# Delta-rule layers: VectorE's inversion half steps shifted by three, the block transpose moved back, one copy moved from GpSimd to ScalarE

## The chip, the cores and the metric

The kernel runs on one core of a Trainium2 chip. The metric is device time in microseconds of one whole launch, lower is better. Profiled times come from one execution that the hardware profiler recorded.

## The reference

The reference is a two-layer audio tower on 16 sequences of 256 steps and 128 channels: a convolutional token mixer (after which 254 steps remain), a Mamba layer with external attention, a mixture of eight experts, two Delta-rule layers with a feed-forward block between them, and a second mixture of experts. All of it is float32. Only the Delta-rule layers matter here. Each computes, per head (eight heads of width 64) and per sequence:

```
q, k = softmax(q), softmax(k);  beta = sigmoid(beta)
for each time step t:                  # state W: 64 x 64, W = 0 at the start
    v_new = beta_t * (v_t - W k_t)
    W     = W + outer(v_new, k_t)
    out_t = W q_t
r = r + out @ out_w.T
```

The recurrence is sequential in t. It is computed in chunks of 127 steps, where all `v_new` of a chunk are the solution of one lower triangular system per head; its matrix holds the products of the scaled keys, and the outputs then are matrix products.

## The kernel before, in words

`fast_weights` is one Delta-rule layer and is called twice. It works on one sequence ("batch") b at a time, in two chunks u = 0 and 1. The work is staged: stage b prepares batch b (projections, softmax, the matrices of its triangular systems), inverts the 32-wide diagonal blocks of batch b-1, and substitutes batch b-2 (joins the blocks, solves, carries the state, forms outputs). There are 16 batches, so stages 0 and 1 lack the later parts and stages 16 to 18 the earlier ones; stages 2 to 15 have all three.

Every engine has its own program for a stage, written out by hand in one fixed order, and each instruction waits in that order on semaphores. Nothing is planned at run time: what stands behind a waiting instruction on the same engine waits too.

- VectorE: `maximum` (L2057) and `shift` (L2066) read the projections of k and q from PSUM; ScalarE's `exp` follows; `sums` (L2072), `inverse_sums` (L2078) and `scale_kb` (L2084) turn them into factors. `turn_blocks` (L2100) transposes the inverted blocks that came back through memory, `add_outputs` (L2115) adds a finished batch to `r`, `rest(u)` (L2091) adds TensorE's join to the right hand side, and `mask_qk(u, r)` (L2106) masks the products of q and k out of PSUM; the masks of chunk 1 wait for `sum_qk(1, 1)`, the last of TensorE's stage.
- VectorE's inversion: `go_on(start, stop)` issues half steps, 62 for a batch. Half step 2j multiplies (L2133, into lane_p), half step 2j+1 adds (L2126, into lane_x). Each waits for the one before. They stand between the other instructions and in long rows.
- GpSimd: scales k and q rows by the factors (L1667, L1669, L1673) and copies the unit matrix into lane_x (L1677) to begin the next batch's inversion.
- ScalarE: the exponentials (L1951) and the copies out of PSUM: the below blocks (L2008), the turned matrices (L1956), the corners (L1983), the solutions (L1977), the matrices a_t (L1962), the state (L2026), v (L1971), outputs (L1991).
- TensorE: projections (L1708), `project_out` (L1900), the turns (L1731), `below_blocks` (L1777) after the block transpose, `corner_blocks` (L1793), `solve_first` (L1807), `join_rest` (L1820), `solve_second` (L1832), `sum_a` (L1746), `sum_qk` (L1762) and the outputs, interleaved by hand.
- SyncE moves blocks through memory. a_t goes out (L1613) and comes back as lane_a (L1621), one batch per partition lane, for the inversion. When the last half step is done, lane_x goes out (L1629) and comes back as x_rows (L1637), for the block transpose, and as x_t (L1641).

VectorE's stage before begins with `maximum("k", 0)` and `go_on(0, 1)` and ends so:

```
rest(1)
go_on(46, 57)
mask_qk(0, 0)
go_on(57, 58)
mask_qk(0, 1)
go_on(58, 2 * BLOCK - 2)
mask_qk(1, 0)
mask_qk(1, 1)
```

Of the kernel before, what the change touches and what calls it, by code (L numbers as in the profile page):

```python
# [20 lines left out]
ALU = mybir.AluOpType  # L21
# [1465 lines left out]
def fast_weights(k, layer, weights, loaded, n_loaded):  # L1487
# [26 lines left out]
    BLOCK = 32  # L1514
    NB = 128 // BLOCK
    LANES_OF = NB * LANES * NH
    with ExitStack() as ctx:
# [129 lines left out]
        @block.gpsimd  # L1647
        def _(pool):
            for u in chunks:
                for t in (k_rows[u], q_rows[u], rhs[u]):  # L1650
                    pool.memset(t[:, :, :], 0.0)  # L1651
            for t in (*kb_first, kb_last):
                pool.memset(t[:, :, :], 0.0)
            pool.memset(state[:, :, :, :], 0.0)
            pool.memset(x_t[:, :, :, :, :], 0.0).then_inc(cleared, 1)  # L1655
            pool.wait_ge(cleared, 1)
            pool.wait_ge(loaded, n_loaded)
            wide = lambda ap: ap.to_broadcast([C, NH, D])

            def stage(b, par, prepares, inverts, substitutes):  # L1660
                if not prepares:
                    return
                c = b * 2
                for u in chunks:
                    pool.wait_ge(s["kb_scale"], c + u + 1)
                    kb = kb_last if u else kb_first[b % 3]
                    pool.tensor_tensor(kb[0:C], k_rows[u][0:C], wide(kb_scale[u][:, :, :]), ALU.mult)\  # L1667
                        .then_inc(s["kb"], 1)
                    pool.tensor_tensor(k_rows[u][0:C], k_rows[u][0:C], wide(total["k"][u][:, :, :]),  # L1669
                                       ALU.mult).then_inc(s["rows_k"], 1)  # L1670
                for u in chunks:
                    pool.wait_ge(s["recip_q"], c + u + 1)
                    pool.tensor_tensor(q_rows[u][0:C], q_rows[u][0:C], wide(total["q"][u][:, :, :]), ALU.mult)\  # L1673
                        .then_inc(s["rows_q"], 1)
                pool.wait_ge(cleared, 1)
                pool.wait_ge(s["x_out"], max(b - 1, 0) * 32)
                pool.tensor_copy(lane_x[par][:, :, :].rearrange("p c i -> p (c i)"), unit).then_inc(s["unit"], 1)  # L1677

            stages(pool, stage)
# [262 lines left out]
        def _(act):  # L1942
            load_exp_ln(act)

            def stage(b, par, prepares, inverts, substitutes):
                c = b * 2

# [56 lines left out]
                exp("k", 1, k_rows[1])  # L2004
                if substitutes:
                    act.wait_ge(s["below_sum"], batches)
                    for g in (0, 2):
                        ins = act.activation(below[rows_of(g + 1)], blocks(bank[rows_of(g + 1), BELOW, :]), ACT.Copy)  # L2008
                    ins.then_inc(s["below"], 1)
                exp("q", 0, q_rows[0])  # L2010
# [6 lines left out]
                exp("q", 1, q_rows[1])  # L2017
# [11 lines left out]
                outputs(0)  # L2029
                copy_v(1)  # L2030
# [9 lines left out]
        def _(dve):  # L2040
# [4 lines left out]
            def stage(b, par, prepares, inverts, substitutes):  # L2045
# [71 lines left out]
                def go_on(start, stop):  # L2117

                    for half_step in range(start, stop) if inverts else ():
                        j, adds = divmod(half_step, 2)  # L2120
                        shape = [2 * LANES_OF, j // 2 + 1, BLOCK - 1 - j]
                        below = lane_x[1 - par][:, 0:shape[1], j + 1:BLOCK]
                        p = lane_p[1 - par][:, 0:shape[1] * shape[2]].rearrange("p (c i) -> p c i", c=shape[1])
                        if adds:
                            dve.wait_ge(product[j], b)
                            dve.tensor_tensor(below, below, p, ALU.add).then_inc(inverted[j], 1)  # L2126
                            continue
                        if j == 0:
                            dve.wait_ge(s["a_in"], b * 32)
                            dve.wait_ge(s["unit"], b)  # L2130
                        else:
                            dve.wait_ge(inverted[j - 1], b)
                        dve.tensor_tensor(p, lane_a[1 - par][:, j:j + 1, j + 1:BLOCK].to_broadcast(shape),  # L2133
                                          lane_x[1 - par][:, 0:shape[1], j:j + 1].to_broadcast(shape), ALU.mult)\
                            .then_inc(product[j], 1)

                maximum("k", 0)
                go_on(0, 1)
                shift("k", 0)
                go_on(1, 2)  # L2140
                maximum("k", 1)
                go_on(2, 3)
                shift("k", 1)
                go_on(3, 4)
# [4 lines left out]
                go_on(4, 5)  # L2149
                sums("k", 0)  # L2150
                go_on(5, 6)
# [4 lines left out]
                go_on(6, 7)  # L2156
                scale_kb(0)
                maximum("q", 0)
                turn_blocks()
                shift("q", 0)  # L2160
                sums("k", 1)
                go_on(7, 8)
                inverse_sums("k", 1)
                go_on(8, 9)
                scale_kb(1)
                maximum("q", 1)
                add_outputs()
                shift("q", 1)
                go_on(9, 15)
                sums("q", 0)  # L2170
                go_on(15, 16)
                inverse_sums("q", 0)
                go_on(16, 24)
                rest(0)
                go_on(24, 28)
                sums("q", 1)
                go_on(28, 29)
                inverse_sums("q", 1)
                go_on(29, 46)
                rest(1)  # L2180
                go_on(46, 57)
                mask_qk(0, 0)
                go_on(57, 58)
                mask_qk(0, 1)
                go_on(58, 2 * BLOCK - 2)
                mask_qk(1, 0)
                mask_qk(1, 1)

# [254 lines left out]
```

## Time and profile before

| | |
|---|---|
| time, median of 3 runs | 2874.54 us (2865.54 to 2876.14) |
| the profiled execution | 2867.19 us, span 2865.4 us |
| busy: PE (TensorE) | 2356.6 us, 82% |
| busy: DVE (VectorE) | 1958.1 us, 68% |
| busy: ACT (ScalarE) | 1220.0 us, 43% |
| busy: POOL (GpSimd) | 649.2 us, 23% |
| inversion half steps | L2126 298.8 us and L2133 271.9 us, 992 of each |
| granted TensorE clock, mean | 0.888 |

Shares are of the whole span, of which the Delta-rule layers are two stretches. In a timeline a row gives the start in us from the span's beginning, the duration, the engine, the line, the operation and the tiles (written <- read); a bracket at the end says how long the engine stood idle before it and what ended that. A granted clock of 1.00 is 2.4 GHz, 0.50 is 1.2 GHz.

### The profile page before, as it was taken

What the parts mean: (1) busy time and instruction counts of PE and PEld (TensorE: products, weight loads), DVE (VectorE), ACT (ScalarE), POOL (GpSimd) and SP (SyncE); (2) the same over time, 40 slices, a digit from 0 to 9 for tenths busy, and PEclk for the clock granted to TensorE, in tenths of its full rate; (3) what the DMA queues carried; (4) which work ended last, traced back from release to release, by engine and by line L of the source; (5) the groups of instructions that cost most, each with busy time, mean ns of one, the idle gap of its engine ahead of it and who ended that gap; (6) DMA issues with size and microseconds to landing.
All of it is one profiled execution on the core that took longest, in us unless ns stands there. A gap on an engine that the chain in (4) does not pass through costs nothing. (4 is left out here: it accounts for less than half of the span.)

```text
span 2865.4 us, 42730 instructions
## 1 busy us (share of the span) xinstructions
PE 2356.6 (82%) x15914; PEld 1378.4 (48%) x15914; DVE 1958.1 (68%) x4395; ACT 1220.0 (43%) x1981; POOL 649.2 (23%) x612
## 2 busy tenths in 40 slices
PE   5757777777766999996899899869599999986698
PEld 2232222222224444433677777654377777764443
DVE  2346888888855777765888888822588888872332
ACT  4555555555552222234444444425244444433332
POOL 0004776666640000002111112100211221110000
PEclk9887998989887999997899899879789999987699
DMA  1000000000010000000222222210022222221000
GB/s 36 0 10 1 0 0 1 0 0 0 1 45 0 1 0 0 1 28 14 51 48 48 45 50 51 46 27 0 23 47 49 52 46 46 46 46 29 1 0 30
DMA packets 280813, 65.82 MB, mean 23 GB/s; under 512 B 272968, under 2 KB 274464, under 8 KB 280224
## 3 DMA queue, kind: packets, MB, share of 16 engines
q1 hardware_dynamic: 280608, 63.09, 11.0%
q8 instruction: 128, 2.10, 0.3%
q14 instruction: 77, 0.63, 0.1%
HBM read 44.20 MB, written 18.86 MB: 22 GB/s over the span
## 5 line engine op out<-in xcount | busy, mean ns | idle before, releaser
L949 POOL TENSOR_TENSOR ma_hc<-ma_state,ma_c 128x508 f32<-128x508 f32 x256 | 298.5, 1183 | 247.3 <-DVE ma_state L1048 143.8
L2126 DVE TENSOR_TENSOR fw_lane_x<-fw_lane_x,fw_lane_p 128x126 f32<-128x126 f32 (+22 forms) x992 | 298.8, 301 | 25.7
L2133 DVE TENSOR_TENSOR fw_lane_p<-fw_lane_a,fw_lane_x 128x126 f32<-128x126 f32 (+22 forms) x992 | 271.9, 274 | 31.8 <-DMA fw_lane_a<-fw_a_dram 6.3
L838 PE MATMUL ma_ps_y<-ma_hc,const 128*128 128x508 f32 x480 | 261.6, 673 | 14.8 <-POOL ma_hc L949 5.1
L1048 DVE TENSOR_TENSOR_SCAN ma_state<-ma_da,ma_ps_dbx 128x510 f32<-128x510 f32 x176 | 214.1, 1216 | 84.9 <-ACT ma_da L921 54.1
L1148 ACT ACTIVATE ex_sig<-ex_gate,ex_gate_scaled 128x508 f32<-128x508 f32 x128 | 87.5, 683 | 271.8 <-PE ex_gate L1118 271.8
L838 PEld LDWEIGHTS ma_ps_y<-ma_hc,const 128*128 128x128 f32 x480 | 98.7, 215 | 154.2 <-issue 116.5
L1977 ACT ACTIVATE fw_u_new<-fw_p 64x512 f32<-64x512 f32 x128 | 75.6, 590 | 213.7 <-PE fw_p L1832 176.5
L1708 PE MATMUL fw_p<-fw_w,xn 128*127 128x512 f32 (+1 forms) x384 | 141.8, 514 | 29.4 <-POOL fw_x_t L1655 21.0
L1651 POOL MEMSET fw_k_rows<- 128x512 f32 x4 | 2.1, 524 | 666.0 <-POOLq L81 666.0
L1667 POOL TENSOR_TENSOR fw_kb_first<-fw_k_rows,fw_kb_scale 127x512 f32<-127x512 f32 x32 | 33.3, 1042 | 498.8 <-DVE fw_kb_scale L2084 498.8
L1109 PE MATMUL ex_total<-ex_weighted,ex_down 128*128 128x508 f32 x256 | 130.7, 592 | 10.8 <-DVE ex_weighted L1173 10.8
L1162 DVE SCALAR_TENSOR_TENSOR ex_gelu<-ex_gate,ex_bias,ex_sig 128x508 f32<-128x508 f32 x128 | 95.6, 747 | 64.1 <-ACT ex_sig L1148 64.1
L921 ACT ACTIVATE ma_da<-ma_dt,ma_a 128x508 f32<-128x508 f32 x176 | 124.1, 710 | 33.3 <-DVE ma_dt L995 33.2
L1118 PE MATMUL ex_gate<-xn,ex_gate_up 128*128 128x508 f32 x256 | 131.8, 596 | 5.1 <-PEq L81 5.1
L1122 PE MATMUL ex_up<-xn,ex_gate_up 128*128 128x508 f32 x256 | 130.8, 593 | 0.0
L1673 POOL TENSOR_TENSOR fw_q_rows<-fw_q_rows,fw_total_q 127x512 f32<-127x512 f32 x64 | 66.7, 1043 | 260.3 <-DVE fw_total_q L2078 260.1
L1042 DVE TENSOR_TENSOR ma_ps_dbx<-ma_ps_b,ma_dtx 128x508 f32<-128x508 f32 x176 | 118.4, 673 | 6.5 <-PE ma_ps_b L816 6.2
L2091 DVE TENSOR_TENSOR fw_rhs<-fw_rhs,fw_p 64x512 f32<-64x512 f32 x64 | 44.3, 692 | 102.0 <-PE fw_p L1820 101.9
L2008 ACT ACTIVATE fw_below<-fw_p 32x512 f32<-32x512 f32 x64 | 37.6, 588 | 178.8 <-PE fw_p L1777 178.5
L1951 ACT ACTIVATE fw_k_rows<-fw_k_rows 127x512 f32<-127x512 f32 x64 | 40.3, 630 | 170.8 <-DVE fw_k_rows L2066 170.8
L2305 DVE TENSOR_TENSOR ex_weighted<-ex_relu,ex_weight 128x508 f32<-128x508 f32 x64 | 43.7, 683 | 100.2 <-ACT ex_relu L2292 100.2
(316 smaller groups left out, 5228.6 us busy)
## 6 DMA issues: line engine op xcount, KB each, us to landing
fw_lane_a<-fw_a_dram SPq DMA_DIRECT2D x64, 256.0 KB, 3.8
fw_a_dram<-fw_a_t SPq DMA_DIRECT2D x128, 64.0 KB, 1.9
fw_x_dram<-fw_lane_x SPq DMA_DIRECT2D x64, 128.0 KB, 2.9
fw_x_rows<-fw_x_dram SPq DMA_DIRECT2D x128, 64.0 KB, 2.2
fw_x_t<-fw_x_dram SPq DMA_DIRECT2D x128, 64.0 KB, 2.2
x_in<-in_x SPq DMA_DIRECT2D x4, 512.0 KB
ex_gate_up<-in_gate_up SPq DMA_DIRECT2D x1, 2048.0 KB
out<-h SPq DMA_DIRECT2D x1, 2032.0 KB, 6.2
```

The source lines that it names most:

```text
L838: pe.matmul(y_sum[h][:, 0:W2], k.ident, hc[(2 * n + h) % 8][:, :], start=n <= 1 and n - 1 in (-1, *PAIRED), stop=n == DS - 1)\
L921: act.activation(decay[:, :, 1:L + 1], two(dt[u][h][:, :]), ACT.Exp, scale=a[:, h, n:n + 1]).then_inc(s["da"], 1)
L949: pool.tensor_tensor(two(hc[m % 8][:, :]), state[m % 4][:, :, 1:L + 1], two(c_kept[n % 2][:, :]), ALU.mult).then_inc(s["hc"], 1)
L1042: dve.tensor_tensor(dbx[h][:, :, 1:L + 1], two(b_all[:, 0:W2]), two(dtx[u][h][:, :]), ALU.mult).then_inc(s["dbx"], 1)
L1048: dve.tensor_tensor_scan(line(state[m % 4][:, :, :]), line(decay), line(driven), 0.0, ALU.mult, ALU.add).then_inc(s["scan"], 1)
L1109: pe.matmul(total[:, 0:W2], down[:, e, j, :], weighted[n % 2][:, :], start=False, stop=n == NHF - 1).then_inc(s["downed"], 1)
L1118: pe.matmul(gate[j][:, 0:W2], gate_up[:, e, j * H:(j + 1) * H], x, start=True, stop=True).then_inc(s["gated"], 1)
L1122: pe.matmul(up[j][:, 0:W2], gate_up[:, e, I0 + j * H:I0 + (j + 1) * H], x, start=True, stop=True).then_inc(s["upped"], 1)
L1162: dve.scalar_tensor_tensor(gelu[j][:, :], gate[j][:, 0:W2], bias[:, e, j:j + 1], sig[j][:, :], ALU.add, ALU.mult).then_inc(s["gelu"], 1)
L1708: pe.matmul(bank[0:C, bk, u * NH:u * NH + n] if name == "beta" else bank[0:C, bk, 0:n], chunk_of(b, u), w[:, at:at + n], start=True, stop= ...
L2126: dve.tensor_tensor(below, below, p, ALU.add).then_inc(inverted[j], 1)
L2133: dve.tensor_tensor(p, lane_a[1 - par][:, j:j + 1, j + 1:BLOCK].to_broadcast(shape), lane_x[1 - par][:, 0:shape[1], j:j + 1].to_broadcast( ...
```

## The change

Five edits, all in `fast_weights`:

1. VectorE's half steps are shifted by three: stage b runs half steps 3 to 61 of batch b-1, and half steps 0 to 2 of batch b itself between and behind its last three masks. All of batch b-1's half steps now stand ahead of the four masks.
2. `turn_blocks` moves from behind `maximum("q", 0)` to behind `shift("q", 1)`; the sums of k 1, the shifts and the maximum of q stand ahead of it.
3. The sums and reciprocals of q, both chunks, move ahead of half step 11; before, those of chunk 1 stood behind `rest(0)`. `add_outputs` moves behind the first sum of q.
4. The copy of the unit matrix into lane_x moves from GpSimd to ScalarE, where it stands between the first outputs and the copy of v of chunk 1. GpSimd is left with the six scalings of a stage.
5. ScalarE's two exponentials of q move ahead of the copies of the below blocks.

TensorE's and SyncE's programs are not changed.

```diff
@@ -1672,9 +1672,6 @@
         pool.wait_ge(s["recip_q"], c + u + 1)
         pool.tensor_tensor(q_rows[u][0:C], q_rows[u][0:C], wide(total["q"][u][:, :, :]), ALU.mult)\
             .then_inc(s["rows_q"], 1)
-    pool.wait_ge(cleared, 1)
-    pool.wait_ge(s["x_out"], max(b - 1, 0) * 32)
-    pool.tensor_copy(lane_x[par][:, :, :].rearrange("p c i -> p (c i)"), unit).then_inc(s["unit"], 1)

 stages(pool, stage)

@@ -1941,9 +1938,16 @@
         @block.scalar
         def _(act):
 load_exp_ln(act)
+act.wait_ge(loaded, n_loaded)

 def stage(b, par, prepares, inverts, substitutes):
     c = b * 2
+
+    def start_lanes():
+        if prepares:
+            act.wait_ge(s["x_out"], max(b - 1, 0) * 32)
+            act.activation(lane_x[par][:, :, :].rearrange("p c i -> p (c i)"), unit, ACT.Copy)\
+                .then_inc(s["unit"], 1)

     def exp(name, u, rows):
         if prepares:
@@ -2002,19 +2006,19 @@
         act.activation(beta[:, :, :, 0], bank[0:C, BETA, 0:LANES * NH].rearrange("p (u h) -> p u h", u=LANES),
                        ACT.Exp, scale=-1.0).then_inc(s["beta_exp"], 1)
     exp("k", 1, k_rows[1])
+    exp("q", 0, q_rows[0])
+    exp("q", 1, q_rows[1])
     if substitutes:
         act.wait_ge(s["below_sum"], batches)
         for g in (0, 2):
             ins = act.activation(below[rows_of(g + 1)], blocks(bank[rows_of(g + 1), BELOW, :]), ACT.Copy)
         ins.then_inc(s["below"], 1)
-    exp("q", 0, q_rows[0])
     copy_v(0)
     turned("kb", 0, TURN_KB[0], kb_t[0])
     turned("k", 0, TURN_K[0], k_t_first)
     corner(0, "corner_upper")
     turned("k", 1, TURN_K[1], k_t_last[b % 3])
     corner(2, "corner_lower")
-    exp("q", 1, q_rows[1])
     turned("kb", 1, TURN_KB[1], kb_t[1])
     solved(0, 0)
     copy_a(0)
@@ -2027,6 +2031,7 @@
                            bank[half(r), SOLVE, 0:NP * D].rearrange("p (n d) -> p n d", n=NP), ACT.Copy)\
                 .then_inc(s["state"], 1)
     outputs(0)
+    start_lanes()
     copy_v(1)
     turned("q", 0, TURN_Q[0], q_t_first)
     solved(1, 0)
@@ -2114,77 +2119,82 @@
             dve.wait_ge(s["projected"], b - 2)
             dve.tensor_tensor(r_at, bank[:, PROJECT, 0:L], r_at, ALU.add).then_inc(s["added"], 1)

-    def go_on(start, stop):
-
-        for half_step in range(start, stop) if inverts else ():
+    def steps(batch, start, stop):
+
+        lanes = batch % 2
+        for half_step in range(start, stop):
             j, adds = divmod(half_step, 2)
             shape = [2 * LANES_OF, j // 2 + 1, BLOCK - 1 - j]
-            below = lane_x[1 - par][:, 0:shape[1], j + 1:BLOCK]
-            p = lane_p[1 - par][:, 0:shape[1] * shape[2]].rearrange("p (c i) -> p c i", c=shape[1])
+            below = lane_x[lanes][:, 0:shape[1], j + 1:BLOCK]
+            p = lane_p[lanes][:, 0:shape[1] * shape[2]].rearrange("p (c i) -> p c i", c=shape[1])
             if adds:
-                dve.wait_ge(product[j], b)
+                dve.wait_ge(product[j], batch + 1)
                 dve.tensor_tensor(below, below, p, ALU.add).then_inc(inverted[j], 1)
                 continue
             if j == 0:
-                dve.wait_ge(s["a_in"], b * 32)
-                dve.wait_ge(s["unit"], b)
+                dve.wait_ge(s["a_in"], (batch + 1) * 32)
+                dve.wait_ge(s["unit"], batch + 1)
             else:
-                dve.wait_ge(inverted[j - 1], b)
-            dve.tensor_tensor(p, lane_a[1 - par][:, j:j + 1, j + 1:BLOCK].to_broadcast(shape),
-                              lane_x[1 - par][:, 0:shape[1], j:j + 1].to_broadcast(shape), ALU.mult)\
+                dve.wait_ge(inverted[j - 1], batch + 1)
+            dve.tensor_tensor(p, lane_a[lanes][:, j:j + 1, j + 1:BLOCK].to_broadcast(shape),
+                              lane_x[lanes][:, 0:shape[1], j:j + 1].to_broadcast(shape), ALU.mult)\
                 .then_inc(product[j], 1)

+    def go_on(start, stop):
+        if inverts:
+            steps(b - 1, start, stop)
+
+    def begin(start, stop):
+        if prepares:
+            steps(b, start, stop)
+
     maximum("k", 0)
-    go_on(0, 1)
+    go_on(3, 4)
     shift("k", 0)
-    go_on(1, 2)
+    go_on(4, 5)
     maximum("k", 1)
-    go_on(2, 3)
+    go_on(5, 6)
     shift("k", 1)
-    go_on(3, 4)
+    go_on(6, 7)
     if prepares:
         dve.wait_ge(s["beta_exp"], b + 1)
         dve.tensor_scalar(beta[:, :, :, :], beta[:, :, :, :], 1.0, None, ALU.add)\
             .then_inc(s["beta_one"], 1)
-    go_on(4, 5)
+    go_on(7, 8)
     sums("k", 0)
-    go_on(5, 6)
+    go_on(8, 9)
     if prepares:
         dve.wait_ge(s["beta_one"], b + 1)
         dve.reciprocal(beta[:, :, :, :], beta[:, :, :, :]).then_inc(s["beta"], 1)
     inverse_sums("k", 0)
-    go_on(6, 7)
+    go_on(9, 10)
     scale_kb(0)
     maximum("q", 0)
+    sums("k", 1)
+    shift("q", 0)
+    inverse_sums("k", 1)
+    maximum("q", 1)
+    scale_kb(1)
+    shift("q", 1)
     turn_blocks()
-    shift("q", 0)
-    sums("k", 1)
-    go_on(7, 8)
-    inverse_sums("k", 1)
-    go_on(8, 9)
-    scale_kb(1)
-    maximum("q", 1)
+    sums("q", 0)
     add_outputs()
-    shift("q", 1)
-    go_on(9, 15)
-    sums("q", 0)
-    go_on(15, 16)
     inverse_sums("q", 0)
-    go_on(16, 24)
+    sums("q", 1)
+    go_on(10, 11)
+    inverse_sums("q", 1)
+    go_on(11, 30)
     rest(0)
-    go_on(24, 28)
-    sums("q", 1)
-    go_on(28, 29)
-    inverse_sums("q", 1)
-    go_on(29, 46)
+    go_on(30, 56)
     rest(1)
-    go_on(46, 57)
+    go_on(56, 2 * BLOCK - 2)
     mask_qk(0, 0)
-    go_on(57, 58)
     mask_qk(0, 1)
-    go_on(58, 2 * BLOCK - 2)
+    begin(0, 1)
     mask_qk(1, 0)
+    begin(1, 2)
     mask_qk(1, 1)
+    begin(2, 3)

 stages(dve, stage)
 stage(B + 2, 0, False, False, False)
```

## Rows read from the trace of the kernel before

**Rows 1.** Windows: length, busy us (instructions) by engine, granted clock, DMA share, GB/s.
```profile
1372.17:1817.20 445.03, 410.48 (x5194) 325.19 (x5193) 385.90 (x1170) 202.61 (x351) 88.24 (x91) 0.90 0.26 48
2079.61:2524.86 445.25, 408.35 (x5194) 323.40 (x5193) 385.91 (x1170) 202.23 (x351) 88.24 (x91) 0.91 0.26 48
1540.70:1574.69 33.99, 31.58 (x401) 25.03 (x400) 29.70 (x92) 15.67 (x27) 6.79 (x7) 0.90 0.27 48
1548.70:1555.70 7.00, 6.31 (x92) 5.46 (x91) 6.69 (x20) 6.27 (x11) 3.08 (x3) 0.51 0.01 4
```

**Rows 2.** VectorE timeline, one stage: start, us, line, operation, tiles, idle before.
```profile
1540.70 0.68 DVE L2057 TENSOR_REDUCE fw_top_k<-fw_p 127x8 f32<-127x512 f32 x1
...
1546.61 0.71 DVE L2100 STREAM_TRANSPOSE fw_x_turned<-fw_x_rows 128x512 f32<-128x512 f32 x1 [0.92 <-DMA fw_x_rows<-fw_x_dram]
...
1549.52 0.41 DVE L2115 TENSOR_TENSOR r<-fw_p,r 128x254 f32<-128x254 f32 x1
...
1550.44 0.78 DVE L2126 TENSOR_TENSOR fw_lane_x<-fw_lane_x,fw_lane_p 128x81 f32<-128x81 f32 x1
...
1557.99 0.69 DVE L2091 TENSOR_TENSOR fw_rhs<-fw_rhs,fw_p 64x512 f32<-64x512 f32 x1 [1.31 <-PE fw_p L1820]
...
1567.70 0.69 DVE L2091 TENSOR_TENSOR fw_rhs<-fw_rhs,fw_p 64x512 f32<-64x512 f32 x1 [0.43 <-PE fw_p L1820]
...
1573.49 1.28 DVE L2106 TENSOR_TENSOR fw_qk<-fw_p,fw_masks 128x512 f32<-128x512 f32 x2
...
1574.69 0.68 DVE L2057 TENSOR_REDUCE fw_top_k<-fw_p 127x8 f32<-127x512 f32 x1
```

**Rows 3.** TensorE timeline of the same stage.
```profile
1547.43 1.20 PE L1777 MATMUL fw_p<-fw_x_turned,fw_a_t 32*32 32x32 f32 x64 [0.44 <-issue]
...
1550.08 1.92 PE L1793 MATMUL fw_p<-fw_x_t,fw_below 32*32 32x32 f32 x64 [0.69 <-DVE r L2115]
...
1556.81 1.14 PE L1820 MATMUL fw_p<-fw_u_new,fw_a_t 64*64 64x64 f32 x16
...
1571.87 1.16 PE L1762 MATMUL fw_p<-fw_q_t_last,fw_kb_t 64*128 64x128 f32 x16
```

**Rows 4.** GpSimd and VectorE timelines, one GpSimd scaling and its neighbours.
```profile
1553.61 1.04 POOL L1673 TENSOR_TENSOR fw_q_rows<-fw_q_rows,fw_total_q 127x512 f32<-127x512 f32 x1 [2.49 <-DVE fw_total_q L2078]
...
1553.77 1.02 DVE L2126 TENSOR_TENSOR fw_lane_x<-fw_lane_x,fw_lane_p 128x115 f32<-128x115 f32 x1
...
1554.82 0.27 DVE L2133 TENSOR_TENSOR fw_lane_p<-fw_lane_a,fw_lane_x 128x110 f32<-128x110 f32 x1
```

**Rows 5.** VectorE timeline, a layer's first stages, then its last.
```profile
1343.37 0.19 DVE L2133 TENSOR_TENSOR fw_lane_p<-fw_lane_a,fw_lane_x 128x31 f32<-128x31 f32 x1 [3.19 <-DMA fw_lane_a<-fw_a_dram]
...
1343.48 0.69 DVE L2066 TENSOR_TENSOR fw_k_rows<-fw_p,fw_top_k 127x512 f32<-127x512 f32 x1
...
1844.32 0.69 DVE L2091 TENSOR_TENSOR fw_rhs<-fw_rhs,fw_p 64x512 f32<-64x512 f32 x1 [0.43 <-PE fw_p L1820]
...
1857.39 0.71 DVE L2100 STREAM_TRANSPOSE fw_x_turned<-fw_x_rows 128x512 f32<-128x512 f32 x1 [4.49 <-DMA fw_x_rows<-fw_x_dram]
```

**Rows 6.** VectorE timeline, two stages whose block transpose came late.
```profile
1581.94 0.71 DVE L2100 STREAM_TRANSPOSE fw_x_turned<-fw_x_rows 128x512 f32<-128x512 f32 x1 [2.26 <-DMA fw_x_rows<-fw_x_dram]
...
1611.27 0.68 DVE L2057 TENSOR_REDUCE fw_top_k<-fw_p 127x8 f32<-127x512 f32 x1
...
1619.12 0.71 DVE L2100 STREAM_TRANSPOSE fw_x_turned<-fw_x_rows 128x512 f32<-128x512 f32 x1 [2.86 <-DMA fw_x_rows<-fw_x_dram]
...
1630.25 0.69 DVE L2091 TENSOR_TENSOR fw_rhs<-fw_rhs,fw_p 64x512 f32<-64x512 f32 x1 [1.06 <-PE fw_p L1820]
```

**Rows 7.** ScalarE timeline, the copy of v.
```profile
1563.92 0.60 ACT L1971 ACTIVATE fw_rhs<-fw_p 127x512 f32<-127x512 f32 x1 [0.61 <-PE fw_p L1855]
```

**Rows 8.** Costliest groups of the page: count, busy us, mean ns, idle before.
```profile
L2126 DVE TENSOR_TENSOR fw_lane_x<-fw_lane_x,fw_lane_p 128x126 f32<-128x126 f32 (+22 forms) x992 | 298.8, 301 | 25.7
```

**Rows 9.** SyncE timeline, the load of lane_a.
```profile
1565.14 1.13 SPq L1621 DMA_DIRECT2D fw_lane_a<-fw_a_dram  x2
```

## The prediction

> **What bounds the kernel now.** I read the windows first, then VectorE's timeline through one steady batch, then TensorE's, ScalarE's and SyncE's beside it. The two Delta-rule layers run 16 stages each (one batch prepared per stage); stages 2 to 15 carry all three parts (softmax of batch b, inversion of b-1, substitution of b-2), and 13 of these took 445.03 us in one layer and 445.25 us in the other [rows 1], so 34.24 us a stage. In the stage from 1540.70 to 1574.69 VectorE was busy 29.70 of 33.99 us and TensorE 31.58: neither is plainly the bound, so the order of the waits decides. I call the start of a stage T0 (maximum of k), the two additions of `rest` R0 and R1, and the block transpose X. VectorE's rows [rows 2] give T0 1540.70, X 1546.61 after 0.92 us idle for a DMA, R0 1557.99 after 1.31 us idle for TensorE, R1 1567.70 after 0.43 us idle for TensorE, next T0 1574.69. So the stage is
>
> 5.91 (T0 to X) + 11.38 (X to R0) + 9.71 (R0 to R1) + 6.99 (R1 to T0) = 33.99.
>
> The reader is to see that the middle two legs end in waits for TensorE (L1820), which VectorE can't shorten by having less to do. X to R0 is a chain: X releases the below blocks on TensorE at 1547.43, they release ScalarE's copies, these the corner blocks at 1550.08, and from there TensorE runs without a gap to the join at 1556.81, which ends at 1557.95 [rows 3]. R0 to R1 is TensorE's own queue again. After R1 TensorE works through to `sum_qk(1)`, 1571.87 to 1573.03 [rows 3], and the two masks that need it start at 1573.49 [rows 2]: only 0.46 us of VectorE's lateness lies in that leg. The loop is therefore: X, TensorE's chain, R0, TensorE's chain, R1, TensorE's chain, the last masks, T0, VectorE's work before X.
>
> TensorE's granted clock is 0.51 over 1548.70 to 1555.70 and 0.90 over the stage [rows 1]: after it stood waiting for X it runs the corner blocks, the turns and the first solve at 1.2 GHz.
>
> **The change part by part.**
>
> *R1 to T0.* Now the last masks wait on VectorE's own half steps. After the change the six half steps 56 to 61 and the first two masks stand ahead of them: 0.7 (R1 itself) + 1.4 (under 0.25 apiece, being narrower than the 0.27 of [rows 4]) + 1.2 + 0.1 = 3.4 us after R1, while `sum_qk(1)` ends 1573.03 - 1567.70 = 5.33 after R1. So a new wait of 2 us appears there, and the leg is 5.33 + 0.05 + two masks at 0.60 (1.28 us for two [rows 2]) + two begun half steps between and behind them at 0.11 (a narrow half step among other work, 1343.37 to 1343.48 [rows 5]) = 6.80, against 6.99: -0.19.
>
> *T0 to X.* Without its DMA wait X would have started at 1545.69, 4.99 after T0. The inversion now ends 2.1 us after R1, 4.7 before T0; the way from its end through both DMAs to X took 7.1 (from just before the masks, 1573.49 less one stage of 33.99, to 1546.61). The rows would be there 2.4 after T0: the wait of 0.92 goes for good. But X is put behind seven more operations: sum of k 1, shift of q 0, a reciprocal, maximum of q 1, a scaling of 8 columns, shift of q 1. What stood from X to the half step behind that second shift took 1550.44 - 1546.61 = 3.83 [rows 2]; less X's own 0.64, the output addition's 0.33 (0.41 long, overlapped) and two half steps' 0.24, that is 2.6. The seven half steps interleaved before it are 3 to 9 instead of 0 to 6, a little wider: +0.1. So X starts 4.99 + 2.6 + 0.1 = 7.65 after T0, against 5.91 in this stage.
>
> *X to R0.* None of TensorE's instructions here changes. ScalarE's two exponentials of q leave the stretch, but with TensorE at the lower clock it runs gapless from corner to join, so nothing is gained; at the full clock up to 1.2, two activations of 0.60 [rows 7]. TensorE waits 1.7 us longer for X than the stage shown [rows 3], so the lower clock comes at least as surely. Two stages of this very trace show what a late X does, since there the DMA made it late [rows 6]: X at 1581.94, 7.25 after T0, and the stage took 1611.27 - 1574.69 = 36.58 (X to R0 then 36.58 - 7.25 - 9.71 - 6.99 = 12.63); X at 1619.12, 7.85 after T0, and R0 came 11.13 later at 1630.25. I take 11.6, ends 11.1 and 12.65. VectorE's arrival at R0 doesn't decide: 15.06 of work before (17.29 less both waits), plus sum and reciprocal of q 1 (0.7), six half steps at 0.33, less three at 0.11, makes 17.4 after T0, and TensorE delivers at 18.8 or later.
>
> *R0 to R1.* TensorE's order is the same: 9.71. ScalarE gets the lane copy ahead of the copy of v, which starts at 1563.92 after waiting 0.61 for TensorE [rows 7]; one 512-column activation, 0.60 by the same row, fits that gap. I take +0.03, ends 0 and 0.6. VectorE has 26 half steps there, at 0.301 each [rows 8] with 0.03 between them 8.6, and R0's 0.7: at most 9.3 of 9.71.
>
> *The begun half steps* need lane_a. SyncE issues it from 1565.14 to 1566.27 [rows 9]; at half of the 7.1 us that two DMA hops took to X it has landed by 1569.8 (estimate), 2.1 after R1; the first begun step comes 3.3 after R1. No wait, but only 1.2 us to spare.
>
> *GpSimd.* One half step took 1.02 us, to the end of a GpSimd scaling beside it that had begun 0.16 earlier, and its neighbour of nearly the same width 0.27 [rows 4]: 0.7 lost per collision. Moving the scalings under sums, shifts and maxima, and the copy to ScalarE, may free about 1 us of VectorE (0 to 2) per stage. It lies in front of waits for TensorE and is worth nothing here. The Trainium skill ("SBUF — State Buffer", Who interferes with whom) says that a VectorE instruction with two SBUF inputs and a GpSimd instruction that reads SBUF exclude each other whole; the 1.02 agrees, and a sum that took VectorE as the bound would book this 1 us as gain.
>
> *Steady stage after:* 7.65 + 11.6 + 9.74 + 6.80 = 35.79, against 34.24: +1.55. Times 28 stages: +43.
>
> *Edges.* In stage 16 nothing is prepared, and X waits for the DMAs: R1 1844.32, X 1857.39, 13.07 [rows 5]. After, the inversion ends 2.1 to 2.5 after R1 and X comes 7.1 later: -3.6. In stage 17 the ten half steps 46 to 55 at 0.301 [rows 8], now before R1, drop out: about -2.8. Per layer -6.4, in all -13. In front, half step 0 of batch 0 waits 3.19 us for lane_a, to 1343.37 [rows 5]; it then stands ahead of two masks and a maximum (about 2.0 with the half steps), of which stage 1 gives back some 0.5: +1.5 per layer, +3 in all.
>
> Sum: +43 - 13 + 3 = +33. The profiled execution took 2867.19 (span 2865.4), so 2900 by its own time; the median of the runs shown is 2874.54, 7 higher, two of the three near 2875. I put the time between both footings: 2903.
>
> **Rivals.**
> 1. *VectorE is the bound after all* (faster). All idle time goes: 33.99 - 0.92 - 1.31 - 0.43, less 1 of collisions, is 30.3 a stage, 28 x (30.3 - 34.24) - 10 = -120, about 2750. For it: VectorE at 29.70 of 33.99. Against it: R0 and R1 end in waits for TensorE, and every leg above holds without VectorE's work. A partial form (TensorE fast enough that VectorE's 17.4 sets R0) gives 17.4 + 9.74 + 6.80 = 33.94 a stage, -8 - 10: about 2853. Together 0.14.
> 2. *No change.* X to R0 falls by ScalarE's 1.2, from 11.6 to 10.4, because the clock rises sooner: stage 34.59, +10 - 10, so 2867 to 2875 by the two footings. For it: the clock's fall isn't the same in every stage (0.90 and 0.91 are means [rows 1]). Against: TensorE now waits longer. With smaller shifts of the same kind up to 2888: 0.20.
> 3. *Lower clock longer* (slower still): the below blocks and the first sum fall into it as well, as in the 36.58 us stage. Stage 7.65 + 12.65 + 9.74 + 6.80 = 36.84: +73 - 10 = +63, about 2937. For it: more idle time per stage. Against: the other late stage needed 11.13. The Trainium skill ("TensorE: Matmul & The Clock Gate", HAM oscillation) describes waits between bursts that put the array back to half its clock each time; the 0.51 above agrees, and by that rule alone every stage would fall, which is this rival's side. 0.10.
> 4. *lane_a late at the begun step.* It decides once lane_a lands over 1.2 us later than estimated; each further us adds 1 us to a stage, since two masks and T0 stand behind it: at 1 us, +28 on the forecast, 2931. 0.06.
>
> The forecast itself has 0.50; its own range is 2889 to 2925. About 0.5% (14 us) is what a measurement of this kernel can tell from no change. Range for 8 in 10: 2866 to 2934. Slower 0.66 (forecast and rivals 3 and 4), same 0.20, faster 0.14.
>
> **What would show it.** Right: X without a DMA wait, 7.5 to 7.8 after T0; R0 with a wait of over 1 us for TensorE; a new wait of about 2 us at the third mask (L2106) for TensorE; a steady stage of 35 to 37 us; TensorE idle over 1.5 us before the below blocks; hardly any half step of 1 us. Wrong: R0 without a wait, or X to R0 near 10, or a stage below 34.3; then it is the leg from X to R0 that I mis-sized. A wait at the first half step between the masks would be rival 4.

## The result, and the profile after

The changed kernel takes 2905.28 us (median of 4 runs, 2902.42 to 2907.01) against 2870.04 for the kernel before in the same comparison (4 runs): ratio 1.0123, 95% interval 1.0103 to 1.0143. It is slower by 35 us; +33 was forecast, as 2903. The profiled execution of the changed kernel took 2902.42 (span 2900.6), 35.23 more than that of the kernel before.

The change moves line numbers: `maximum` is now L2062, `rest` L2096, the block transpose L2105, the masks L2111, the half steps L2132 (add) and L2139 (multiply), below, corner, first solve and join of TensorE L1774, L1790, L1804 and L1817.

The windows of the kernel after, read as [rows 1] (length, busy us by engine, granted clock, DMA share, GB/s). First the 13 steady stages of each layer, then two neighbouring stages, then in each of these two the stretches from below blocks to corner blocks, corner blocks to first solve, and first solve to join:

```profile
1371.22:1837.73 466.51, 420.81 (x5194) 335.15 (x5194) 376.42 (x1170) 211.47 (x364) 80.20 (x78) 0.88 0.25 46
2095.25:2561.35 466.10, 420.23 (x5194) 334.73 (x5194) 376.23 (x1170) 211.46 (x364) 80.20 (x78) 0.88 0.25 46
1551.02:1586.20 35.18, 31.73 (x402) 25.20 (x401) 28.93 (x91) 16.27 (x28) 6.17 (x6) 0.90 0.25 47
1586.20:1622.69 36.49, 33.03 (x402) 26.46 (x401) 28.95 (x92) 16.27 (x28) 6.17 (x6) 0.86 0.25 45
1559.39:1562.19 2.80, 2.52 (x68) 2.08 (x69) 2.77 (x8) 1.25 (x3) 2.28 (x3) 0.62 0.03 6
1562.19:1565.94 3.75, 3.75 (x73) 3.35 (x73) 3.41 (x11) 2.82 (x6) 0.56 (x1) 0.50 0.00 0
1565.94:1568.53 2.59, 2.59 (x33) 2.40 (x33) 2.08 (x8) 1.65 (x3) 0.00 (x0) 0.81 0.00 0
1594.58:1597.83 3.25, 2.96 (x69) 2.53 (x70) 3.22 (x8) 1.26 (x3) 2.73 (x3) 0.50 0.02 5
1597.83:1601.58 3.75, 3.75 (x73) 3.36 (x73) 3.34 (x13) 2.81 (x6) 0.11 (x1) 0.50 0.00 0
1601.58:1605.01 3.43, 3.43 (x33) 3.19 (x32) 1.69 (x6) 1.64 (x3) 0.00 (x0) 0.58 0.02 5
```

The reader is to see that VectorE got less to do (376.42 us busy against 385.90 in [rows 1]) while the 13 stages grew from 445.03 to 466.51: 35.9 us a stage. Stages of 35.18 and 36.49 alternate, and they differ in the granted clock between below blocks and join.

VectorE's timeline of the kernel after: the front of a layer, two stages, the tail of the layer. These answer to [rows 2, 4 and 5].

```profile
1341.08 0.19 DVE L2139 TENSOR_TENSOR fw_lane_p<-fw_lane_a,fw_lane_x 128x31 f32<-128x31 f32 x1 [4.57 <-DMA fw_lane_a<-fw_a_dram]
...
1551.02 0.68 DVE L2062 TENSOR_REDUCE fw_top_k<-fw_p 127x8 f32<-127x512 f32 x1
...
1558.59 0.70 DVE L2105 STREAM_TRANSPOSE fw_x_turned<-fw_x_rows 128x512 f32<-128x512 f32 x1
...
1561.82 1.04 DVE L2139 TENSOR_TENSOR fw_lane_p<-fw_lane_a,fw_lane_x 128x100 f32<-128x100 f32 x1
...
1569.71 0.69 DVE L2096 TENSOR_TENSOR fw_rhs<-fw_rhs,fw_p 64x512 f32<-64x512 f32 x1 [1.45 <-PE fw_p L1817]
...
1579.42 0.69 DVE L2096 TENSOR_TENSOR fw_rhs<-fw_rhs,fw_p 64x512 f32<-64x512 f32 x1 [1.16 <-PE fw_p L1817]
...
1582.72 0.18 DVE L2139 TENSOR_TENSOR fw_lane_p<-fw_lane_a,fw_lane_x 128x31 f32<-128x31 f32 x1
1584.80 0.69 DVE L2111 TENSOR_TENSOR fw_qk<-fw_p,fw_masks 128x512 f32<-128x512 f32 x1 [1.90 <-PE fw_p L1759]
...
1586.20 0.68 DVE L2062 TENSOR_REDUCE fw_top_k<-fw_p 127x8 f32<-127x512 f32 x1
...
1593.78 0.70 DVE L2105 STREAM_TRANSPOSE fw_x_turned<-fw_x_rows 128x512 f32<-128x512 f32 x1
...
1606.19 0.69 DVE L2096 TENSOR_TENSOR fw_rhs<-fw_rhs,fw_p 64x512 f32<-64x512 f32 x1 [2.75 <-PE fw_p L1817]
...
1866.13 0.69 DVE L2096 TENSOR_TENSOR fw_rhs<-fw_rhs,fw_p 64x512 f32<-64x512 f32 x1 [1.15 <-PE fw_p L1817]
1875.69 0.71 DVE L2105 STREAM_TRANSPOSE fw_x_turned<-fw_x_rows 128x512 f32<-128x512 f32 x1 [0.89 <-DMA fw_x_rows<-fw_x_dram]
```

From these rows the first stage is 7.57 (T0 to X) + 11.12 (X to R0) + 9.71 (R0 to R1) + 6.78 (R1 to T0) = 35.18, the second 7.58 + 12.41 up to R0. The transpose has no wait in front of it any more; in these two stages all waits of VectorE are for TensorE, at R0, R1 and the third mask.

TensorE's timeline of the same two stages, as [rows 3]:

```profile
1559.39 1.47 PE L1774 MATMUL fw_p<-fw_x_turned,fw_a_t 32*32 32x32 f32 x64 [2.01 <-issue]
1562.19 1.92 PE L1790 MATMUL fw_p<-fw_x_t,fw_below 32*32 32x32 f32 x64 [0.28 <-issue]
...
1568.53 1.14 PE L1817 MATMUL fw_p<-fw_u_new,fw_a_t 64*64 64x64 f32 x16
...
1594.58 1.92 PE L1774 MATMUL fw_p<-fw_x_turned,fw_a_t 32*32 32x32 f32 x64 [2.01 <-issue]
1597.83 1.92 PE L1790 MATMUL fw_p<-fw_x_t,fw_below 32*32 32x32 f32 x64 [0.28 <-issue]
```

Before, it stood idle 0.44 us ahead of the below blocks; now it is 2.01. In the second stage the below blocks already run at half the clock (1.92 us), and from the first solve to the join the granted clock is 0.58 against 0.81.

### The profile page after: what moved, and what is told of

Read it like the earlier page. It is cut to its first block and busy times, and to the rows that moved or that the text cites. A ratio compares the mean times of both kernels' runs of the same rounds, so it can differ in the third digit from the quotient of the medians.

```text
span 2900.6 us, 42700 instructions
## 1 busy us (share of the span) xinstructions
PE 2378.0 (82%) x15914; PEld 1394.9 (48%) x15914; DVE 1934.4 (67%) x4395; ACT 1240.9 (43%) x2013; POOL 629.2 (22%) x580
## 5 line engine op out<-in xcount | busy, mean ns | idle before, releaser
L2139 DVE TENSOR_TENSOR fw_lane_p<-fw_lane_a,fw_lane_x 128x126 f32<-128x126 f32 (+22 forms) x992 | 289.1, 291 | 37.7 <-DMA fw_lane_a<-fw_a_dram 10.0
L2132 DVE TENSOR_TENSOR fw_lane_x<-fw_lane_x,fw_lane_p 128x126 f32<-128x126 f32 (+22 forms) x992 | 251.5, 254 | 27.8
L2096 DVE TENSOR_TENSOR fw_rhs<-fw_rhs,fw_p 64x512 f32<-64x512 f32 x64 | 44.2, 691 | 145.0 <-PE fw_p L1817 145.0
L2111 DVE TENSOR_TENSOR fw_qk<-fw_p,fw_masks 128x512 f32<-128x512 f32 x128 | 85.1, 686 | 68.0 <-PE fw_p L1759 67.1
L1705 PEld LDWEIGHTS fw_p<-fw_w,xn 128*127 128x127 f32 x384 | 64.5, 202 | 102.2 <-issue 72.1
```

The source lines that it names most:

```text
L1705: pe.matmul(bank[0:C, bk, u * NH:u * NH + n] if name == "beta" else bank[0:C, bk, 0:n], chunk_of(b, u), w[:, at:at + n], start=True, stop= ...
L2139: dve.tensor_tensor(p, lane_a[lanes][:, j:j + 1, j + 1:BLOCK].to_broadcast(shape), lane_x[lanes][:, 0:shape[1], j:j + 1].to_broadcast(shap ...
```

## The experiments

Means below are over the 26 steady stages of both layers (stages 2 to 14). For the kernel before the legs are 6.33, 11.23, 9.70 and 6.98, in sum 34.24; after the change 7.58, 11.80, 9.71 and 6.78, in sum 35.87. Outside the two layers, where the code is the same, the profiled executions differ by up to 12 us (1678 to 1690), so times of two comparisons a few us apart aren't told apart; stages and legs are.

**Two parts alone, and two undone.** These four ran together; the kernel before took 2864.09 beside them.

The late transpose alone, on the kernel before:

```diff
 maximum("q", 0)
-turn_blocks()
 shift("q", 0)
...
 shift("q", 1)
+turn_blocks()
 go_on(9, 15)
```

> The kernel before with one edit: the block transpose behind the second shift of q. Leg theory (the loop runs through the transpose and TensorE): T0 to X grows from 6.3 to about 8.2, the other legs stay (11.6, 9.7, 7.0), a steady stage near 36.5 against 34.24 and no gain at the edges: about +60 us, 2930. Rival (VectorE is the bound, the late transpose only takes its DMA wait away): the 0.9 us wait goes, a stage near 33.3, about -25 us, 2845.

Measured: 2959.82, ratio 1.0342 (1.0310 to 1.0374), +96. The sign is that of the loop of waits; VectorE did the same work. The size is above what was expected: X came 8.4 us after T0, since nine half steps and the output addition stand ahead of it here, and X to R0 took 12.31 in the mean, near the long form of [rows 6] in nearly every stage: the lower clock is there from the below blocks on (1.92 us, against 1.20 in [rows 3]). VectorE's and TensorE's rows of one stage of it:

```profile
1566.05 0.70 DVE L2100 STREAM_TRANSPOSE fw_x_turned<-fw_x_rows 128x512 f32<-128x512 f32 x1
...
1578.41 0.69 DVE L2091 TENSOR_TENSOR fw_rhs<-fw_rhs,fw_p 64x512 f32<-64x512 f32 x1 [3.61 <-PE fw_p L1820]
```

```profile
1566.85 1.92 PE L1777 MATMUL fw_p<-fw_x_turned,fw_a_t 32*32 32x32 f32 x64 [2.92 <-issue]
```

The half steps alone (edit 1), each piece between three half steps on, with the transpose and the sums of q where they were:

```diff
-go_on(0, 1)
+go_on(3, 4)
...
-go_on(46, 57)
+go_on(49, 2 * BLOCK - 2)
 mask_qk(0, 0)
-go_on(57, 58)
 mask_qk(0, 1)
-go_on(58, 2 * BLOCK - 2)
+begin(0, 1)
 mask_qk(1, 0)
+begin(1, 2)
 mask_qk(1, 1)
+begin(2, 3)
```

> The kernel before with one edit: the half steps shifted by three, all of a batch's ahead of the masks, the next batch's first three among the masks; the transpose stays where it was. Leg theory: X at about 5.1 after T0 without a wait, but TensorE is held by the first turn until about 6.4; R0 about 16.8 after T0, R1 9.7 later, T0 6.8 later, a stage near 33.3, with the edges -13 and +3: about -36 us, 2834. Rival (the new wait of the masks for TensorE is what made the changed kernel slower): a stage of 35 or more, slower than before.

Measured: 2827.92, ratio 0.9879 (0.9850 to 0.9908), -36: this part alone beats both kernels. Legs 5.04, 10.86, 9.70, 6.78: 32.38. That the difference is just the -36 expected is in part luck: the stage is 0.9 shorter than expected, since R0 comes 15.9 after T0 and not 16.8, which is -52 for 28 stages, and the edges gave -2 and not -10. The two layers of the profiled execution are 51 us shorter, but it took 7 us more outside them, and the median of the runs is 5 above it. One stage of it, VectorE:

```profile
1573.28 0.70 DVE L2100 STREAM_TRANSPOSE fw_x_turned<-fw_x_rows 128x512 f32<-128x512 f32 x1
...
1583.83 0.69 DVE L2091 TENSOR_TENSOR fw_rhs<-fw_rhs,fw_p 64x512 f32<-64x512 f32 x1 [0.29 <-PE fw_p L1820]
```

The waits of VectorE in the steady stages of one layer (from 1380 to 1790), in the kernel before and then with edit 1 alone (1374 to 1795); columns are the sum, the count and the longest:

```profile
DVE fw_rhs L2091 <- PE fw_p L1820: 19.2, 23, 2.6
DVE fw_x_turned L2100 <- DMA fw_x_rows<-fw_x_dram: 16.0, 12, 2.9
```

```profile
DVE fw_rhs L2091 <- PE fw_p L1820: 14.9, 26, 1.3
DVE fw_top_k L2057 <- PE fw_p L1708: 0.2, 1, 0.2
```

The DMA wait ahead of the transpose, 16.0 us in 12 stages, is gone, and X comes 1.3 us earlier on average; the earlier X also shortens the next leg (10.86 against 11.23): the below blocks follow TensorE's first turn without a gap, at 6.3 after T0, and in the stage shown the granted clock from them to the join is 1.00, where in most stages before it was 0.63 to 0.65.

The change with its transpose put back behind the first maximum of q:

```diff
 maximum("q", 0)
+turn_blocks()
 sums("k", 1)
...
 shift("q", 1)
-turn_blocks()
 sums("q", 0)
```

> The changed kernel with one edit undone: the transpose stands behind the first maximum of q again. Leg theory: X at 5.1, the below blocks at 6.4, but ScalarE's copies of them stand behind the second exponential of q and start only near 9.0 after T0 (they start at 9.9 in the changed kernel), so R0 comes only some 0.8 us sooner: a stage near 35.1, about 2884. If the place of the transpose alone were the whole cost (rival): a stage near 33.8, about 2850.

Measured: 2862.57, ratio 0.9994 (0.9982 to 1.0006). It gives back 43 us, 21 more than expected, and its stage of 34.22 is nearer to the rival's 33.8 than to 35.1; yet with the same early X as edit 1 alone it is 35 us behind it. VectorE's rows, and TensorE's corner blocks of the same stage:

```profile
1544.49 0.68 DVE L2062 TENSOR_REDUCE fw_top_k<-fw_p 127x8 f32<-127x512 f32 x1
...
1549.49 0.70 DVE L2105 STREAM_TRANSPOSE fw_x_turned<-fw_x_rows 128x512 f32<-128x512 f32 x1
...
1562.08 0.69 DVE L2096 TENSOR_TENSOR fw_rhs<-fw_rhs,fw_p 64x512 f32<-64x512 f32 x1
...
1571.62 0.69 DVE L2096 TENSOR_TENSOR fw_rhs<-fw_rhs,fw_p 64x512 f32<-64x512 f32 x1 [0.97 <-PE fw_p L1817]
```

```profile
1554.72 1.20 PE L1790 MATMUL fw_p<-fw_x_t,fw_below 32*32 32x32 f32 x64 [2.13 <-ACT fw_below L2014]
```

R0 has no wait: VectorE itself arrives there 17.59 us after T0, since both sums of q and the half steps up to 29 stand ahead of it. This holds in 18 of the 26 stages; in the other eight R0 waits for TensorE. The expectation had ScalarE's copies of the below blocks right (they start 8.94 after T0) and the rest of the leg wrong: it took TensorE to be as slow behind them as in the changed kernel and left VectorE's arrival out. In those 18 stages the corner blocks ran in 1.20, and the join ended 15.7 or 17.2 after T0.

So VectorE's lateness is only one part of the 35 us. By the ends of the join alone R0 would have come 17.0 after T0 in the mean (an estimate from the 26 stages), against 15.9 in edit 1 alone, where ScalarE's copies start at 7.55, and 17.85 as measured. About half of the loss thus lies in TensorE's chain, whose corner blocks wait longer for ScalarE's copies since edit 5 puts the exponentials ahead of them, and half in VectorE's arrival, which edit 3 makes late. Edit 3 or 5 without the other, on the kernel of edit 1, was not tried.

That kernel with the exponentials of q put back as well, both right behind the copies of the below blocks (before, the second one stood further back, behind the corner copies, so this is not quite edit 5 undone):

```diff
 exp("k", 1, k_rows[1])
-exp("q", 0, q_rows[0])
-exp("q", 1, q_rows[1])
 if substitutes:
...
+exp("q", 0, q_rows[0])
+exp("q", 1, q_rows[1])
 copy_v(0)
```

> The changed kernel with two edits undone: the transpose behind the first maximum of q, and both exponentials of q behind the copies of the below blocks. Leg theory: below blocks at 6.4, corner blocks at 9.1, R0 at 17.3 after T0, where VectorE arrives at the same time; a stage near 33.8, with the edges about -22 us against before, 2848. Rival (the shifted half steps or the moved copy carry the loss): a stage of 35 or more.

Measured: 2888.09, ratio 1.0080 (1.0050 to 1.0109), 26 us slower than with edit 5 where faster was expected: a miss in sign. The stage is 35.15, as the rival had it, but not for the rival's reason: the half steps and the copy by themselves lose nothing (2828 and 2827). VectorE's rows show why:

```profile
1560.46 0.70 DVE L2105 STREAM_TRANSPOSE fw_x_turned<-fw_x_rows 128x512 f32<-128x512 f32 x1
...
1564.88 0.69 DVE L2077 TENSOR_REDUCE fw_total_q<-fw_q_rows 127x8 f32<-127x512 f32 x1 [1.17 <-ACT fw_q_rows L1955]
...
1574.00 0.69 DVE L2096 TENSOR_TENSOR fw_rhs<-fw_rhs,fw_p 64x512 f32<-64x512 f32 x1
```

The first sum of q now waits 1.17 us for ScalarE's exponential behind the below copies, and since VectorE's arrival decides R0 here, R0 comes 0.95 later (18.54 after T0 against 17.59). Edit 5 serves edit 3: it brings the exponentials in time for the sums, at the price of later below copies.

**Four more**, again together; the kernel before took 2867.12 beside them (13 runs).

More work for VectorE, in the changed kernel; the two reductions are read by nothing:

```diff
+if substitutes:
+    for n in range(2):
+        dve.tensor_reduce(spare[n][:, :, :], heads(masks[0:C, 0:NH * D]), AX, ALU.max)
 rest(0)
```

> The changed kernel with two more reductions of the masks on VectorE in each stage that substitutes, right ahead of the first addition of rest; nobody reads their results. A reduction of this size takes 0.68 us there, 0.60 from start to start, so VectorE gets 1.2 us more work a stage. Theory (the loop of waits between X, TensorE and the additions sets the stage): the first addition stands 1.45 us idle for TensorE in the short stage of the changed kernel and more in the long one, so the work disappears in that wait: 2905, within 4 us, a stage of 35.9, the wait at the first addition shrunk to 0.25 and 1.5 us. Rival (VectorE's amount of work sets the stage): 1.2 x 28 = +34, 2939, a stage of 37.1.

Measured: 2910.71, ratio 1.0151 (1.0122 to 1.0179), 5 us above the changed kernel by medians from two comparisons (8 by the ratios, whose intervals overlap), a little outside the 4 us expected and far from +34. The two layers together took 1223.6 us in its profiled execution and 1222.8 in that of the changed kernel. The stage is 35.84 against 35.87. The wait at R0 took the work, in a short stage and in a long one:

```profile
1573.73 1.27 DVE L2190 TENSOR_REDUCE fw_spare<-fw_masks 127x8 f32<-127x512 f32 x2
1575.25 0.69 DVE L2097 TENSOR_TENSOR fw_rhs<-fw_rhs,fw_p 64x512 f32<-64x512 f32 x1 [0.25 <-PE fw_p L1818]
...
1611.69 0.69 DVE L2097 TENSOR_TENSOR fw_rhs<-fw_rhs,fw_p 64x512 f32<-64x512 f32 x1 [1.51 <-PE fw_p L1818]
```

More work for TensorE where it stands idle, in the changed kernel; the products are overwritten:

```diff
 turn("kb", 0, kb_first[b % 3], TURN_KB[0], "kb", "beta_exp", b + 1)
+if prepares and substitutes:
+    pe.wait_ge(s["out_t"], outputs_before)
+    for _ in range(3):
+        pe.matmul(bank[0:C, BELOW, 0:NH * D], chunk_of(b, 0), w[:, 0:NH * D], start=True, stop=True)
 below_blocks()
```

> The changed kernel with three more TensorE products of 512 columns, written to the bank of the below blocks and overwritten there, between the first turn and the below blocks, where TensorE otherwise stands idle 2.0 us for the late block transpose. The results are used nowhere. Theory (the late transpose costs through the lower clock behind that wait, as well as through the wait itself): the clock stays at 1.0 through the corner blocks and the first solve, X to R0 falls from 11.8 to between 9.7 and 10.5 where VectorE's own arrival takes over, the stage comes to 33.8 to 34.6: 2845 to 2870. Rival (the lower clock isn't the matter, or the added products only delay the below blocks): 2905 or more, X to R0 still 11.8 or above.

Measured: 2860.91, ratio 0.9980 (0.9960 to 1.0001): 44 us less than the changed kernel, by doing more. X stands where it stood (7.60 after T0). X to R0 falls from 11.80 to 10.14. A stage of it on TensorE:

```profile
1589.53 2.74 PE L1913 MATMUL fw_p<-fw_w,xn 128*127 128x512 f32 x6
1592.19 1.20 PE L1774 MATMUL fw_p<-fw_x_turned,fw_a_t 32*32 32x32 f32 x64
...
1594.73 1.20 PE L1790 MATMUL fw_p<-fw_x_t,fw_below 32*32 32x32 f32 x64 [0.75 <-issue]
...
1599.05 1.14 PE L1817 MATMUL fw_p<-fw_u_new,fw_a_t 64*64 64x64 f32 x16
```

The below blocks follow the products without a gap, the corner blocks take 1.20 us, not 1.92, and the granted clock from the below blocks to the join is 1.00. In 16 of the 26 stages it is so, and X to R0 is 9.70, with no wait at R0: again VectorE's own 17.28 after T0. In the other ten the clock still falls (0.80 from below blocks to join), and the leg takes 10.85. The below blocks now wait for the products, not for X, and start 0.5 us later than in the changed kernel (8.88 against 8.38 after T0); what the filler takes away is the lower clock, and this was worth 1.4 us in a short and 2.7 in a long stage (11.12 and 12.42 against 9.70), up to where VectorE's arrival takes over.

Edit 4 beside edit 1, GpSimd's copy taken out and ScalarE's put in as in the change:

```diff
-pool.tensor_copy(lane_x[par][:, :, :].rearrange("p c i -> p (c i)"), unit).then_inc(s["unit"], 1)
...
 outputs(0)
+start_lanes()
 copy_v(1)
```

> The kernel before with the shifted half steps alone (2828 us, stage 32.38) and, added to it, the copy of the unit matrix on ScalarE instead of GpSimd (edit 4). Theory: the copy fits ScalarE's gap ahead of the copy of v and frees VectorE of one collision with GpSimd, about 0.3 to 0.7 us a stage that lies in front of waits for TensorE: 2828, within 6 us, stage 32.2 to 32.5. Rival (VectorE's amount of work sets the stage once the transpose is early): 0.5 x 28 = 14 us less, 2814. Third: the copy is late for the copy of v and the stage grows by up to 0.6: 2845.

Measured: 2827.12, ratio 0.9852 (0.9823 to 0.9882), 0.8 us from edit 1 alone by medians (8 by the ratios, whose intervals overlap). The half steps took 8 us less in the whole launch (290.6 + 271.7 against 298.9 + 271.5, from the groups by line), a quarter of a microsecond a stage, and the stage did not get shorter (32.45 against 32.38).

The loop shortened further, on that kernel (first TensorE, then VectorE):

```diff
+below_blocks()
 turn("kb", 0, kb_first[b % 3], TURN_KB[0], "kb", "beta_exp", b + 1)
-below_blocks()
...
-maximum("q", 0)
 turn_blocks()
+maximum("q", 0)
+add_outputs()
 shift("q", 0)
...
-add_outputs()
...
-go_on(19, 27)
+go_on(19, 25)
 rest(0)
-go_on(27, 31)
+go_on(25, 31)
```

> The kernel of the shifted half steps and the copy on ScalarE, with the loop shortened further: the block transpose ahead of the first maximum of q (0.6 us earlier, 4.4 us after T0), TensorE's below blocks ahead of its first turn, the output addition right behind that maximum, and two half steps more behind the first addition of rest. Theory (the loop of waits): T0 to X 4.45 instead of 5.04, X to R0 10.5 to 11.0 as before, the other two legs unchanged at 9.7 and 6.8: stage 31.4 to 31.9, 2800 to 2816. Rival (VectorE's own work now sets the first addition, 15.4 to 16 us after T0): stage 32.2 or above, 2825 or more.

Measured: 2811.59, ratio 0.9803 (0.9776 to 0.9831), the fastest of all. Legs 4.69, 10.93, 9.67, 6.78: stage 32.07, within the theory's time, but between its stage (31.9 at most) and the rival's (32.2). VectorE's waits in 1373 to 1790:

```profile
DVE fw_rhs L2096 <- PE fw_p L1817: 6.6, 12, 0.9
DVE fw_x_turned L2105 <- DMA fw_x_rows<-fw_x_dram: 3.9, 7, 0.8
```

In 15 of the 26 stages R0 has no wait and VectorE's work is the bound, as the rival had it, though by little: in the shortest ones, of 31.2 to 31.4, the join ends 0.12 us before R0. The rest is the DMA again, which X now meets (up to 5.5 after T0), and the lower clock in stages whose X to R0 is 11.46 instead of 10.56 (0.82 from below blocks to join against 1.00).

## Why the prediction was right, step by step

- *VectorE is not the bound of the changed kernel.* Shown: 1.2 us more of VectorE's work a stage left the stage at 35.84, and 9.5 us less of it in 13 stages came with 21 us more time.
- *T0 to X: 7.65 forecast, 7.58 measured*, without a wait in all 26 stages. The prediction says seven operations and names six; six are right, and its 2.6 us come from rows and not from the count.
- *X to R0: 11.6 forecast, 11.80 measured*, but it is no single value: stages of 11.12 and 12.42 take turns. The two late stages of [rows 6], 11.13 and 12.63, were just these two. Those of the forecast's lower end and of rival 3 hold in turn, and 11.6 lies between them. That the two would take turns was not forecast, so that their mean comes this near to 11.6 is in part luck. That the lower clock behind the wait of 2.01 us is in this leg is shown by the filler products, which took it away in 16 of 26 stages with X where it was. The Trainium skill ("TensorE: Matmul & The Clock Gate", HAM oscillation) describes waits after which the clock falls each time. The trace agrees in that the clock fell in every stage (0.53 or 0.63 from below blocks to join), but it did so by two sizes in turn, and why stays open.
- *One link of the chain from X to R0 was misread, without weight here.* The row of the corner blocks [rows 3] names VectorE's output addition as what released them, not ScalarE's copies (both ended within 0.1 us, at 1549.93 and 1549.85); after the change the addition is done 2 us before them.
- *R0 to R1: 9.74 forecast, 9.71 measured.* The lane copy (1574.92 for 0.62, then the copy of v from 1575.64) fitted the gap ahead of the copy of v; ScalarE's timeline, as [rows 7]:

```profile
1574.92 0.62 ACT L1949 ACTIVATE fw_lane_x<-fw_masks 128x512 f32<-128x512 f32 x1
1575.64 0.60 ACT L1975 ACTIVATE fw_rhs<-fw_p 127x512 f32<-127x512 f32 x1
```

- *R1 to T0: 6.80 forecast, 6.78 measured*, with the new wait at the third mask of 1.24 to 1.91 us, over 1.7 in 22 of the 26 stages (2 forecast).
- *VectorE's arrival at R0: 17.4 forecast.* The wait of 1.45 ahead of 1569.71 puts it at 17.24 after T0; with the transpose back it sets R0 itself at 17.59. This is the partial form of rival 1, which forecast 2853 for the case that TensorE delivers early enough; the filler products made that case in 16 of 26 stages, and it took 2861.
- *lane_a: no wait forecast, 1.2 us to spare.* In 26 steady stages VectorE waited for it four times, 1.4 us in all. Rival 4 was nearer than it looked, but such a wait of up to 0.6 us is taken off the one for TensorE at the mask behind it, which is 1.24 to 1.64 in these four stages.
- *GpSimd: about 1 us of VectorE freed a stage, worth nothing.* These are the page's two groups of half steps, to set beside the table ahead and [rows 8]:

```profile
L2139 DVE TENSOR_TENSOR fw_lane_p<-fw_lane_a,fw_lane_x 128x126 f32<-128x126 f32 (+22 forms) x992 | 289.1, 291 | 37.7 <-DMA fw_lane_a<-fw_a_dram 10.0
L2132 DVE TENSOR_TENSOR fw_lane_x<-fw_lane_x,fw_lane_p 128x126 f32<-128x126 f32 (+22 forms) x992 | 251.5, 254 | 27.8
```

  298.8 + 271.9 before and 289.1 + 251.5 after are 30.1 us less, 0.94 for each of 32 batches. "Hardly any half step of 1 us" was too much: one a stage is left (1561.82, 1.04), where there were two. The rule of the Trainium skill ("SBUF — State Buffer", Who interferes with whom) agrees with that row again, since a GpSimd scaling ran from 1561.71 for 1.04. The time that a sum with VectorE as the bound would book as gain was had here, and the kernel was slower.
- *Edges: -13 and +3 forecast.* R1 to X in stage 16 fell from 13.07 to 9.56 (1866.13 to 1875.69) in one layer and from 13.26 to 9.46 in the other, R1 to X in stage 17 by 2.88 and 1.44: -11.6. In front T0 of stage 0 to T0 of stage 2 grew by 1.54 and 1.09: +2.6. The first begun half step waits 4.57 us there.

The sum of what was measured is 28 x 1.63 - 11.6 + 2.6 = +36.6, against +35.2.

What the prediction did not say is that the parts pull in opposite directions and don't add up:

| kernel | us | stage |
|---|---|---|
| before (in its three comparisons) | 2864 to 2870 | 34.24 |
| edit 1 alone | 2828 | 32.38 |
| edits 1 and 4 | 2827 | 32.45 |
| edits 1, 3 and 4 (5 nearly undone) | 2888 | 35.15 |
| edits 1, 3, 4 and 5 | 2863 | 34.22 |
| all five | 2905 | 35.87 |
| edit 2 alone | 2960 | 37.44 |

The gain of edit 1 (36 us) is used up by edits 3 and 5 together (35), which make both VectorE and TensorE's chain late at R0, and edit 2 adds 43 on top. On the kernel before, edit 2 alone costs 96, so edits 1, 3 and 5 also soften it: X then comes 7.58 and not 8.44 after T0, and its next leg takes its long form (12.42) only every other time. Which of them does more was not tried.

## What to carry to other kernels

Cut a steady stage into legs at the instructions that end in waits for another engine, and ask of every moved instruction which leg it now lies in: a filler moved from behind a chain's head to ahead of it lengthens the loop, even where its engine has idle time in every stage. Late stages that a trace already holds (here through a slow DMA) are experiments for free: they forecast the two values of X to R0 within 0.25 us. Where a change bundles several moves, time each alone; here one of five, by itself, was the faster kernel.

## What the runs showed of the hardware that was not expected

- A wait of the same 2.01 us on TensorE, ahead of the same work, had two outcomes in turn: below blocks of 1.47 us, with a granted clock of 0.62 from their start to the corner blocks, or of 1.92 with 0.50, and with them stages of 35.18 and 36.49, through both layers. Why they take turns was not tried. The clock is no constant cost of a wait; a mean over several stages has to be taken.
- Nor does a wait of this length always bring the fall at once: with the transpose put back, TensorE stood idle 2.13 us ahead of the corner blocks, and in 18 of 26 stages these still took 1.20 us, in ten of them with a granted clock of 1.00 up to the join. What TensorE did before the wait differs there (the below blocks follow its other work without a gap); whether that is the reason was not tried.
- Products whose results nobody reads made the kernel 44 us faster, by filling that wait: in the stage shown the corner blocks then took 1.20 us and not 1.92, at a granted clock of 1.00.
